# Two graph attention layers: one scaling product and one rounding per head in place of two and two

## The chip, the cores and the metric

The kernel runs on 8 cores of one Trainium2 chip. Each core holds 2 of the 16 graphs and works without the others. The metric is the time on the device in microseconds, that of the slowest core; lower is better.

## The reference, cut to what matters

Two graph attention layers, each with a residual and a layer norm, on 16 graphs of 1024 nodes with 512 features and 8 heads of 64 columns. The second layer has no relu and its own weights; otherwise it is computed alike.

```python
xh = (x @ W).reshape(B, N, H, 64)                    # projection, 8 heads
scores = leaky_relu(a_src[..., :, None] + a_dst[..., None, :] + bias, 0.2)
att = softmax(where(A > 0, scores, -inf), axis=-1)
x = layernorm(x + relu(att @ xh))
```

The leaky relu has two branches, so the exponential of a score is a product of a factor of the row and a factor of the column, one pair of factors where the sum is positive and another where it is negative. The kernel never forms the scores: it needs, for each head, a matrix of 0 and a constant that marks the edges with a positive sum (`pos`), one for the edges with a negative sum (`neg`), and two scaled copies of the projected values, one for either sign.

## The kernel before, in words

A core makes four passes (units): graph 0 and 1 in layer 0, graph 0 and 1 in layer 1. A pass has 8 heads, so there are 32 heads G in all, and each head has 8 iterations `it`, one per tile of 128 nodes. In a head TensorE multiplies 128 x 128 tiles of `pos` and `neg` with the scaled values (`attend`, line 999). While head G runs there, the other engines prepare head G + 1, and between its tiles TensorE projects the values for the next pass. The order of every engine is written out by hand, by tables of slots such as `SIGNS` (line 590) and `EDGES_AT` (line 896); each engine works through its list in order, and semaphores hold it where something isn't ready.

What is prepared for a head, and by whom:

- ScalarE turns rows of sums in PSUM into signs, tile by tile (`sign_tile`, line 489, 1024 elements): tiles 0 and 1 at iteration 0, tile 2 at 2, tiles 3 and 4 at 3, then one at each of 4, 5 and 6. TensorE makes the rows for the head after next at the end of a head (line 972).
- VectorE makes `neg` (line 749) and `pos` (line 756) of two tiles at a time from signs and mask: chunk 0 at iteration 1, chunk 1 at 3, chunk 2 at 4, chunk 3 at 6. Between them it reads the accumulators from PSUM (line 772), combines the head before (lines 782 to 797), adds the residual (lines 807 and 809) and does fills and statistics for the norms.
- POOL multiplies the projected values and a column of ones (65 columns, 8 tiles, 520 elements per partition) by the two factors of a column: `y[:, 0]` for one sign, `y[:, 1]` for the other (`scale_head`, line 398).
- TensorE takes values in fp16, in two parts. ScalarE rounds `y` to the high part (`high_part`, line 497): half 0 at iteration 1, between the signs of tiles 1 and 2, half 1 at iteration 2, behind the sign of tile 2. The rest, `y` less its high part, is the low part: POOL makes it for half 0 (`low_part_v`, line 404), VectorE for half 1 at iteration 4, between `neg` and `pos` of chunk 2 (`low_part_q`, line 762).

There is one `y`, so each half of it is written for head G only when the low part of head G - 1 has read that half: the product of half 0 waits for POOL's own low part, that of half 1 for VectorE's. `y_parts`, `neg` and `pos` have two buffers. TensorE begins a head when both low parts and the chunks of edges are there. POOL's list around a head is: the two products for the next head, low part, then norm factors for the pass before, loads of the adjacency matrix and sums of the projected values (`h_sum`, line 431), where the pass has them.

```python
act.wait_ge(scaled, 2 * G + k + 1)                   # ScalarE, line 494
pool.wait_ge(rounded, 2 * G + 1)                     # POOL, line 402
dve.wait_ge(rounded, 2 * G + 2)                      # VectorE, line 761
```

Of the kernel before, what the change touches and what calls it, by code (L numbers as in the profile page):

```python
# [27 lines left out]
ALU = mybir.AluOpType  # L28
ACT = mybir.ActivationFunctionType
# [6 lines left out]
P = 128  # L36
T = N // P
F = D // P
KD = K + 1
# [30 lines left out]
def gat_two_layers(nc, x, adj, W0, att0, b0, W1, a1, a2, ident_in, select_in, out):  # L70
    ctx = ExitStack()
    with ctx:
# [29 lines left out]
        h_ones = [sb(f"h_ones{q}", [P, T, H, KD], fp32) for q in range(B)]  # L102
# [10 lines left out]
        uvpq = [sb(f"uvpq{q}", [P, 4, T, H], fp32) for q in range(B)]  # L113
# [12 lines left out]
        y = sb("y", [P, 2, T, KD], fp32)  # L126
        y_parts = [sb(f"y_parts{k}", [P, 2, T, PARTS, KD], fp16) for k in range(2)]
# [82 lines left out]
        attended = sem("attended")  # L210
# [7 lines left out]
        rounded = sem("rounded")  # L218
# [12 lines left out]
        lo_q = sem("lo_q")  # L231
# [8 lines left out]
        scaled = sem("scaled")  # L240
        lo_v = sem("lo_v")
# [5 lines left out]
        def wait(eng, s, value):  # L247
            if value > 0:
                eng.wait_ge(s, value)
# [96 lines left out]
        def _(pool):  # L346
# [38 lines left out]
            def scale_head(G):  # L385

                u, h = divmod(G, H)
                q = graph(u)
                if h == 0:
                    pool.wait_ge(factors, u + 1)  # L390
                    pool.wait_ge(low_copied, T * (u + 1))
                    pool.wait_ge(bounds_col, u + 1)
                if h == HEADS_HALF:
                    pool.wait_ge(high_copied, T * (u + 1))
                for k, split in ((0, lo_v), (1, lo_q)):
                    wait(pool, split, G)
                    factor = uvpq[q][:, 2 + k, :, h:h + 1].to_broadcast([P, T, KD])
                    nc.gpsimd.tensor_tensor(y[:, k], h_ones[q][:, :, h, :], factor, ALU.mult).then_inc(scaled, 1)  # L398

            def low_part_v(G):  # L400

                pool.wait_ge(rounded, 2 * G + 1)
                yp = y_parts[G % 2]
                nc.gpsimd.tensor_tensor(yp[:, 0, :, 1, :], y[:, 0], yp[:, 0, :, 0, :], ALU.subtract).then_inc(lo_v, 1)  # L404

# [40 lines left out]
            for u in range(UNITS):  # L446
                prep, ends = u + 1 < UNITS, u > 0
                for h in range(H):
                    G = H * u + h
# [31 lines left out]
        def _(act):  # L481
# [7 lines left out]
                nc.scalar.activation(neg[G % 2][:, t, :], s_ps[:, :], ACT.Sign,  # L489
                                     bias=sd[graph(u)][:, t, H + h:H + h + 1], saturate=False).then_inc(signed, 1)  # L490

            def high_part(G, k):

                act.wait_ge(scaled, 2 * G + k + 1)
                if k == 0:
                    wait(act, attended, T * (G - 1))
                nc.scalar.activation(y_parts[G % 2][:, k, :, 0, :], y[:, k], ACT.Copy).then_inc(rounded, 1)  # L497

            def copy_xT(u, t):
                n = T * u + t  # L500
# [78 lines left out]
            exponentials(0)  # L579
            sign_tile(0, 0)  # L580
            sign_tile(0, 1)
            high_part(0, 0)
            sign_tile(0, 2)
            high_part(0, 1)
            copy_high(0, 6)
            copy_high(0, 7)
            for t in range(3, T - V_SIGNS):
                sign_tile(0, t)

            SIGNS = {0: (0, 1), 2: (2,), 3: (3, 4), 4: (5,), 5: (6,), 6: (7,)}  # L590
            PART = {1: 0, 2: 1}
            for u in range(UNITS):
                prep, ends = u + 1 < UNITS, u > 0
                for h in range(H):
                    G = H * u + h
                    for it in range(T):
# [3 lines left out]
                        if h < H - 1 or prep:  # L600
                            for t in SIGNS.get(it, ()):
                                sign_tile(G + 1, t)
                            if it in PART:
                                high_part(G + 1, PART[it])
                        if ends and job(APPLY, s) is not None:
                            for t in range(PAIR * job(APPLY, s), PAIR * (job(APPLY, s) + 1)):
                                apply_tile(u - 1, t)
# [15 lines left out]
        def _(dve):  # L623
# [134 lines left out]
            def low_part_q(G):  # L758

                yp = y_parts[G % 2]  # L760
                dve.wait_ge(rounded, 2 * G + 2)
                nc.vector.tensor_tensor(yp[:, 1, :, 1, :], y[:, 1], yp[:, 1, :, 0, :], ALU.subtract).then_inc(lo_q, 1)  # L762

            def read_acc(G, it):
# [132 lines left out]
            for u in range(UNITS):  # L897
                prep, ends = u + 1 < UNITS, u > 0
                for h in range(H):
                    G = H * u + h  # L900
                    last = G == HEADS - 1
                    ahead = h < H - 1 or prep
                    for it in range(T):
# [26 lines left out]
                        if u == 0 and job(SCORE_W, s) is not None:  # L930
                            k = job(SCORE_W, s)
# [265 lines left out]
```

## Time and profile before

| | |
|---|---|
| median of 3 runs | 565.21 us (564.73 to 565.96) |
| profiled execution | 564.9 us |
| its span, slowest core (1) | 562.9 us; the other cores 557.7 to 562.3 us |
| busy: VectorE, TensorE, ScalarE, POOL | 88%, 82%, 65%, 40% of the span |

The span runs from the first to the last instruction of the slowest core; the execution's own time is 2.0 us longer. All times in the rows below are from the start of the span of core 1.

### The profile page before, as it was taken

The page shows a single profiled execution, that of the slowest core. Times are in us where ns is not written, and L with a number is a line of the kernel's source. Part 1 is how long each engine was busy: PE and PEld are TensorE (multiplying, and loading weights), DVE is VectorE, ACT ScalarE, POOL GpSimd, SP SyncE. Part 2 cuts the span into 40 slices and gives each one's busy share as a digit, 9 for nine tenths or more (in the row PEclk, how much of TensorE's full clock was granted, in tenths as well). Part 3 has the DMA queues.
Part 4 walks back from the last instruction along what each step waited for, and adds up shares of the span by engine and source line. Part 5 has one row for each costly group of instructions (what it writes and reads, how often), then busy time and mean ns, then how long its engine had stood idle before and what let it go on. Part 6 is the DMA issues. An engine that isn't in the chain of part 4 may idle for free.

```text
span 562.9 us, 20130 instructions; the slowest of 8 cores (557.7 to 562.9 us)
## 1 busy us (share of the span) xinstructions
PE 463.2 (82%) x9086; PEld 418.1 (74%) x9086; DVE 492.9 (88%) x808; ACT 365.0 (65%) x490; POOL 223.2 (40%) x229
## 2 busy tenths in 40 slices
PE   3299597798897989799998988899989896788580
PEld 2287487687796979598887887798879795778580
DVE  1467899999999799989897999998997999999995
ACT  1131668565675767699783769799756779778604
POOL 1012465231312653755221755653215637452203
PEclk9699988998997989799998999899999997889795
DMA  8895051210000000000000000000000001110003
GB/s 174 217 226 78 2 77 24 35 23 2 2 2 2 2 3 3 2 2 2 2 3 2 3 2 2 2 3 3 3 2 2 2 4 76 40 41 2 3 3 149
DMA packets 14821, 17.34 MB, mean 31 GB/s; under 512 B 7056, under 2 KB 8208, under 8 KB 14736
## 3 DMA queue, kind: packets, MB, share of 16 engines
q1 hardware_dynamic: 10720, 11.08, 6.6%
q0 software_dynamic: 2304, 4.20, 5.3%
q8 instruction: 71, 1.16, 0.8%
q10 hardware_dynamic: 1712, 0.79, 0.7%
q14 instruction: 14, 0.11, 0.1%
HBM read 16.06 MB, written 4.19 MB: 36 GB/s over the span
## 4 chain that ended last, share of the span: by engine, by line
DVE 52%; PE 30%; DMA 5%; issue 5%; ACT 5%; POOL 2%; SPq 0%; ACTq 0%; POOLq 0%; DVEq 0%
PE acc L999 15%; DVE neg L749 12%; DVE pos L756 10%; DVE xs L826 5%; PE wide L1047 5%; DVE sums L772 4%; DMA xs<-in_x 4%; ACT neg L489 3%; DVE total L782 3%; PE wide L1035 3%; DVE o L797 3%; DVE y_parts L762 2%; DVE mask L656 2%; DMA adj_rows<-in_adj 2%; DVE xs L809 2%
## 5 line engine op out<-in xcount | busy, mean ns | idle before, releaser
L489 ACT ACTIVATE neg<-s_ps,sd 128x1024 fp8e4<-128x1024 f32 x253 | 267.1, 1120 | 52.3 <-PE s_ps L972 52.3
L999 PE MATMUL acc<-y_parts,pos 128*128 128x65 f16 x4096 | 185.8, 198 | 38.4 <-DVE pos L756 32.0
L999 PEld LDWEIGHTS acc<-y_parts,pos 128*128 128x128 fp8e4 x4096 | 164.1, 101 | 58.0 <-DVE pos L756 35.3
L999 PE MATMUL acc<-y_parts,neg 128*128 128x65 f16 x4096 | 180.6, 197 | 0.0
L999 PEld LDWEIGHTS acc<-y_parts,neg 128*128 128x128 fp8e4 x4096 | 155.6, 100 | 0.0
L398 POOL TENSOR_TENSOR y<-h_ones,uvpq 128x520 f32<-128x520 f32 x64 | 89.7, 1411 | 93.1 <-DVE y_parts L762 78.5
L749 DVE SCALAR_TENSOR_TENSOR neg<-neg,mask 128x512 int32<-128x512 int32 x128 | 107.6, 841 | 11.6 <-ACT neg L489 11.5
L756 DVE TENSOR_TENSOR pos<-neg,mask 128x512 int32<-128x512 int32 x128 | 112.6, 880 | 2.9
L404 POOL TENSOR_TENSOR y_parts<-y,y_parts 128x520 f16<-128x520 f32 x32 | 43.3, 1353 | 64.2 <-ACT y_parts L497 64.2
L772 DVE TENSOR_TENSOR sums<-acc,uvpq 128x390 f32<-128x390 f32 (+1 forms) x97 | 49.0, 505 | 11.7 <-PE acc L999 11.6
L1047 PE MATMUL wide<-weight,xT 128*128 128x272 f32 x192 | 53.3, 424 | 0.0
L1035 PE MATMUL wide<-weight,xT 128*128 128x256 f32 x192 | 51.0, 412 | 0.0
L555 ACT ACTIVATE xs<-xs,shift,rstd 128x512 f32<-128x512 f32 x32 | 24.3, 811 | 31.7 <-POOL shift L416 31.7
L497 ACT ACTIVATE y_parts<-y 128x520 f16<-128x520 f32 x64 | 41.7, 651 | 1.4 <-POOL y L398 1.0
L1047 PEld LDWEIGHTS wide<-weight,xT 128*128 128x128 f32 x192 | 36.7, 201 | 6.7
L1035 PEld LDWEIGHTS wide<-weight,xT 128*128 128x128 f32 x192 | 37.4, 204 | 5.0
L431 POOL TENSOR_TENSOR h_sum<-h_sum,h_ones 128x512 f32<-128x512 f32 x24 | 36.0, 1500 | 6.2 <-ACT h_ones L527 4.6
L411 POOL TENSOR_SCALAR rstd<-mv 128x2 f32<-128x2 f32 x16 | 6.3, 393 | 68.9 <-DVE mv L837 44.3
L826 DVE SCALAR_TENSOR_TENSOR xs<-h_mean,empty,xs 128x512 f32<-128x512 f32 x32 | 32.7, 1025 | 0.1
L350 POOL DMA_DIRECT2D adj_rows<-in_adj x16 | 9.1, 570 | 58.5 <-PE s_ps L1011 38.6
L782 DVE TENSOR_TENSOR total<-sums 128x520 f32<-128x520 f32 (+1 forms) x35 | 27.8, 794 | 0.9
L797 DVE SCALAR_TENSOR_TENSOR o<-total,bound,inv 128x512 f32<-128x512 f32 (+1 forms) x35 | 27.8, 794 | 0.1
(127 smaller groups left out, 432.2 us busy)
## 6 DMA issues: line engine op xcount, KB each, us to landing
xs<-in_x SPq DMA_DIRECT2D x8, 512.0 KB, 12.7
adj_rows<-in_adj POOLq DMA_DIRECT2D x16, 256.0 KB, 7.9
out_x<-xs SPq DMA_DIRECT2D x8, 512.0 KB, 2.8
weight<-in_W SPq DMA_DIRECT2D x8, 128.0 KB, 5.4
weight<-in_W ACTq DMA_DIRECT2D x1, 512.0 KB, 6.2
weight<-in_W SPq DMA_DIRECT2D x1, 512.0 KB, 16.1
att_vec<-in_a SPq DMA_DIRECT2D x2, 256.0 KB, 6.9
att_vec<-in_att ACTq DMA_DIRECT2D x1, 256.0 KB, 17.7
```

The costliest lines, as they stand in the source:

```text
L398: nc.gpsimd.tensor_tensor(y[:, k], h_ones[q][:, :, h, :], factor, ALU.mult).then_inc(scaled, 1)
L404: nc.gpsimd.tensor_tensor(yp[:, 0, :, 1, :], y[:, 0], yp[:, 0, :, 0, :], ALU.subtract).then_inc(lo_v, 1)
L489: nc.scalar.activation(neg[G % 2][:, t, :], s_ps[:, :], ACT.Sign, bias=sd[graph(u)][:, t, H + h:H + h + 1], saturate=False).then_inc(signe ...
L749: nc.vector.scalar_tensor_tensor(n32, n32, SIGN_TO_EDGE, m32, ALU.logical_shift_right, ALU.bitwise_and).then_inc(neg_made, 1)
L756: nc.vector.tensor_tensor(p32, n32, m32, ALU.bitwise_xor).then_inc(edges, 1)
L772: nc.vector.tensor_tensor(sums[G % 2][:, a:b], acc[n % ACCS][:, 0:(b - a) * W2].rearrange("p (t k c) -> p t k c", k=2, c=KD), factor.to_br ...
L782: nc.vector.tensor_tensor(total[:, tiles, :], s[:, tiles, 0, :], s[:, tiles, 1, :], ALU.add)\
L797: nc.vector.scalar_tensor_tensor(o[:, tiles, :], total[:, tiles, 0:K], bound[q][:, 0:1], inv[:, tiles, :].to_broadcast([P, ct, K]), ALU.mu ...
L826: nc.vector.scalar_tensor_tensor(x_t, h_mean[q][:, :], empty[q][:, t, :], x_t, ALU.mult, ALU.add)\
L999: last = nc.tensor.matmul(acc[bank % ACCS][:, at:at + KD], edge[:, t, cols], y_parts[G % 2][:, k, t, part], start=(t == 0 and part == 0), ...
L1035: last = nc.tensor.matmul(high_bank(u, t)[:, 0:HALF], xT_block(u, t, k), weight[layer(u)][:, k, HIGH], start=(k == 0), stop=(k == F - 1))
L1047: last = nc.tensor.matmul(low_bank(u, t)[:, cols], xT_block(u, t, k), weight[layer(u)][:, k, cols], start=(k == 0), stop=(k == F - 1))
```

## The change

POOL waits for both low parts of the head before and then writes both halves of `y` with one product of 1040 elements; the projected values are read twice through a repeated dimension. ScalarE rounds both halves with one instruction, at iteration 2 behind the sign of tile 2; the rounding at iteration 1 is gone. POOL's and VectorE's low parts both wait for this one rounding. The semaphores `scaled` and `rounded` count once per head.

```diff
-                for k, split in ((0, lo_v), (1, lo_q)):
-                    wait(pool, split, G)
-                    factor = uvpq[q][:, 2 + k, :, h:h + 1].to_broadcast([P, T, KD])
-                    nc.gpsimd.tensor_tensor(y[:, k], h_ones[q][:, :, h, :], factor, ALU.mult).then_inc(scaled, 1)
+                wait(pool, lo_v, G)
+                wait(pool, lo_q, G)
+                factor = uvpq[q][:, 2:4, :, h:h + 1].to_broadcast([P, 2, T, KD])
+                h_both = h_ones[q][:, :, h, :].rearrange("p t (a c) -> p a t c", a=1).to_broadcast([P, 2, T, KD])
+                nc.gpsimd.tensor_tensor(y[:, :], h_both, factor, ALU.mult).then_inc(scaled, 1)
...
-                pool.wait_ge(rounded, 2 * G + 1)
+                pool.wait_ge(rounded, G + 1)
...
-            def high_part(G, k):
-
-                act.wait_ge(scaled, 2 * G + k + 1)
-                if k == 0:
-                    wait(act, attended, T * (G - 1))
-                nc.scalar.activation(y_parts[G % 2][:, k, :, 0, :], y[:, k], ACT.Copy).then_inc(rounded, 1)
+            def high_parts(G):
+
+                act.wait_ge(scaled, G + 1)
+                wait(act, attended, T * (G - 1))
+                nc.scalar.activation(y_parts[G % 2][:, :, :, 0, :], y[:, :], ACT.Copy).then_inc(rounded, 1)
...
-            high_part(0, 0)
             sign_tile(0, 2)
-            high_part(0, 1)
+            high_parts(0)
...
-            PART = {1: 0, 2: 1}
+            PARTS_AT = 2
...
-                            if it in PART:
-                                high_part(G + 1, PART[it])
+                            if it == PARTS_AT:
+                                high_parts(G + 1)
...
-                dve.wait_ge(rounded, 2 * G + 2)
+                dve.wait_ge(rounded, G + 1)
```

## Rows read from the trace of the kernel before

**Rows 1.** The page: busy us (share) of each engine; the chain's shares.

```profile
PE 463.2 (82%) x9086; PEld 418.1 (74%) x9086; DVE 492.9 (88%) x808; ACT 365.0 (65%) x490; POOL 223.2 (40%) x229
...
DVE 52%; PE 30%; DMA 5%; issue 5%; ACT 5%; POOL 2%; SPq 0%; ACTq 0%; POOLq 0%; DVEq 0%
```

**Rows 2.** Waits: who waited for whom, us in total, times, longest us.

```profile
POOL y L398 <- DVE y_parts L762: 78.5, 17, 8.3
...
PE acc L999 <- DVE pos L756: 32.0, 16, 2.8
...
ACT y_parts L497 <- POOL y L398: 1.0, 2, 0.7
```

**Rows 3.** Groups by line: shapes, count | busy us, mean ns | idle before.

```profile
L489 ACT ACTIVATE neg<-s_ps,sd 128x1024 fp8e4<-128x1024 f32 x253 | 267.1, 1120 | 52.3 <-PE s_ps L972 52.3
...
L756 DVE TENSOR_TENSOR pos<-neg,mask 128x512 int32<-128x512 int32 x128 | 112.6, 880 | 2.9
...
L398 POOL TENSOR_TENSOR y<-h_ones,uvpq 128x520 f32<-128x520 f32 x64 | 89.7, 1411 | 93.1 <-DVE y_parts L762 78.5 <-DVE uvpq L727 13.6 <-POOL h_ones L379 0.2
...
L497 ACT ACTIVATE y_parts<-y 128x520 f16<-128x520 f32 x64 | 41.7, 651 | 1.4 <-POOL y L398 1.0
```

**Rows 4.** Timeline, 210 to 220 us: start us, us, engine, line, tiles.

```profile
210.95 1.52 POOL L398 TENSOR_TENSOR y<-h_ones,uvpq 128x520 f32<-128x520 f32 x1
...
211.57 1.45 DVE L756 TENSOR_TENSOR pos<-neg,mask 128x512 int32<-128x512 int32 x1
...
214.31 1.45 POOL L398 TENSOR_TENSOR y<-h_ones,uvpq 128x520 f32<-128x520 f32 x1 [1.84 <-DVE y_parts L762]
...
214.75 0.55 DVE L772 TENSOR_TENSOR sums<-acc,uvpq 128x390 f32<-128x390 f32 x1
...
215.23 1.08 DVE L749 SCALAR_TENSOR_TENSOR neg<-neg,mask 128x512 int32<-128x512 int32 x1
...
216.34 0.69 DVE L756 TENSOR_TENSOR pos<-neg,mask 128x512 int32<-128x512 int32 x1
...
219.74 0.64 ACT L497 ACTIVATE y_parts<-y 128x520 f16<-128x520 f32 x1
```

**Rows 5.** Timeline at 62 us: the first head's two products.

```profile
62.02 2.09 POOL L398 TENSOR_TENSOR y<-h_ones,uvpq 128x520 f32<-128x520 f32 x2 [0.18 <-POOL h_ones L379]
```

**Rows 6.** Timeline at 251 us, ScalarE: the two roundings of a head.

```profile
251.16 0.65 ACT L497 ACTIVATE y_parts<-y 128x520 f16<-128x520 f32 x1
...
253.44 0.66 ACT L497 ACTIVATE y_parts<-y 128x520 f16<-128x520 f32 x1
```

**Rows 7.** Timeline, 258 to 263 us: both products behind line 762, and TensorE's next head.

```profile
258.23 0.69 DVE L762 TENSOR_TENSOR y_parts<-y,y_parts 128x520 f16<-128x520 f32 x1
258.32 3.00 POOL L398 TENSOR_TENSOR y<-h_ones,uvpq 128x520 f32<-128x520 f32 x2
...
258.84 1.56 DVE L756 TENSOR_TENSOR pos<-neg,mask 128x512 int32<-128x512 int32 x1
...
260.79 1.08 DVE L749 SCALAR_TENSOR_TENSOR neg<-neg,mask 128x512 int32<-128x512 int32 x1
...
261.91 0.69 DVE L756 TENSOR_TENSOR pos<-neg,mask 128x512 int32<-128x512 int32 x1
...
262.40 0.68 PE L999 MATMUL acc<-y_parts,pos 128*128 128x65 f16 x16
```

**Rows 8.** Timeline at 84 us: two products against one operation of VectorE.

```profile
83.78 2.90 DVE L749 SCALAR_TENSOR_TENSOR neg<-neg,mask 128x512 int32<-128x512 int32 x1
84.00 2.11 POOL L398 TENSOR_TENSOR y<-h_ones,uvpq 128x520 f32<-128x520 f32 x2
```

**Rows 9.** Timeline, 231 to 234 us: both products around a head's last `pos`.

```profile
231.32 3.00 POOL L398 TENSOR_TENSOR y<-h_ones,uvpq 128x520 f32<-128x520 f32 x2
...
231.94 1.44 DVE L756 TENSOR_TENSOR pos<-neg,mask 128x512 int32<-128x512 int32 x1
...
233.44 0.40 PE L999 MATMUL acc<-y_parts,pos 128*128 128x65 f16 x4 [2.77 <-DVE pos L756]
```

## The prediction, made before the changed kernel ran

> **What bounds the kernel now.** I read the page first. VectorE is busy 88% of the span and carries 52% of the chain that ended last, TensorE 82% and 30%, ScalarE 65% and 5%, POOL 40% and 2% [rows 1]. The two engines whose instructions the change merges are therefore not the bound by themselves; what matters is what they do to VectorE. The waits show where the bound passes on: TensorE's matmuls of a head wait for `pos` edges of line 756, 16 times, 32.0 us, at most 2.8 us [rows 2]. A head's matmuls need all four chunks of edges within their first 0.7 us, so the event that opens a head is the last `pos` of that head on VectorE. What lies on VectorE just ahead of it is dear, and what lies earlier in the head is cheap wherever VectorE then idles for a sign tile.
>
> The second reading is the mean against the undisturbed duration. Line 756 takes 880 ns on the average of 128 [rows 3], but 0.69 us at 216.34, where nothing else runs [rows 4]: 24 us of the span are lost in this line alone. The timeline shows to what. A `pos` that starts at 211.57, in the middle of a POOL product (210.95 to 212.47), takes 1.45 us and ends 0.55 us after the product; a `neg` started at 215.23 inside the next product (214.31 to 215.76) takes 1.08 us and also ends 0.55 us after it, while the PSUM read at 214.75 inside the same product keeps its 0.55 us [rows 4]. So a VectorE operation with two SBUF inputs that starts during a POOL product stands still until that product is over. The reverse shows too: with no such neighbour the two products of a head take 2.09 us together, 1.04 us each [rows 5], against a mean of 1411 ns [rows 3].
>
> The Trainium skill says this of the chip in general (SBUF — State Buffer, "SBUF: two separate sides"): POOL and a VectorE operation with two SBUF inputs compete for one port pair, which is an exclusive lock held for the whole instruction. The trace agrees (the 1.45 us above), and by that rule alone a product of twice the length holds the lock twice as long without a break.
>
> **The change part by part.**
>
> *ScalarE.* 64 roundings of 651 ns go and 32 of 1040 elements come. From 520 elements in 651 ns and the sign's 1024 in 1120 ns [rows 3], 1040 are about 1.13 us, so some 32 x (2 x 0.65 - 1.13) = 5 us of work leave ScalarE. Little of it reaches the end, because the merged rounding stands at the place of the second. Where ScalarE has other work and a wait between the two (one at 251.16, the next at 253.44 [rows 6]), the saving falls into that wait, while the second grows by 0.48 us by that slope; I take 0.43 us, as neighbouring activations overlap a little. The sign tiles behind it, and with them the edges, move by that much. ScalarE hardly waits for a product today (twice, 1.0 us in all [rows 2]); with the product ending some 1.04 us later it has about 4 us in most heads (a product that ends at 215.76, its rounding at 219.74 [rows 4]). Without that cover, as in the first head and the last two, the signs come about 1.5 us later, and I count nothing for it, as those heads wait for VectorE anyway.
>
> *POOL's low part.* It is released by the merged rounding, so it starts some 1.5 us later than now. It has time: the second rounding of 253.44 [rows 6] belongs to the head that opens at 262.40 [rows 7]. It still shuts VectorE out for about 0.8 us, at another operation; I take the move as zero, between -0.8 us (it falls beside a bn_stats or a read) and +0.8 us (it leaves such a neighbour).
>
> *POOL's product.* One takes 2.09 us if 1040 elements cost what two of 520 do [rows 5]. It waits for both low parts of the head before. Of 32 heads, 17 now have their second product waiting for the low part of line 762 (78.5 us in all [rows 2]); there the first product ran early, in front of the first edges. In the other 15 the two already run together. Now the bounds for a hold of 2.09 us. From above, a `neg` at 83.78 that met two products in one piece took 2.90 us, 2.2 us more than the 0.69 us of an undisturbed operation of this size [rows 4, 8]. From below, a product beside operations that don't need the port costs nothing. Between them I go by the next operation.
>
> (a) Single product after line 762. The hold grows by 1.04 us; the read inside it was already covered. The example is the `neg` at 215.23, kept until the product from 214.31 is over [rows 4]: it ends 1.04 us later, and so does the last `pos`, of 216.34, behind it. What goes is the early hold (the `pos` of 211.57 loses 0.76 us). That is a gain only where VectorE doesn't idle for a sign tile between the two places.
>
> (b) Both products after line 762 [rows 7]. Today `pos` loses 1.56 - 0.69 = 0.87 us to the first, the read slips in beside the second, and `neg` loses 1.08 - 0.69 = 0.39 us: 1.26 us. In one piece the hold begins at the end of line 762 (258.92) and ends at 261.01; `pos` ends 0.55 us later, at 261.56, having lost 2.03 us, and read and `neg` follow with nothing left to hide. Loss 0.77 us, plus 0.43 us from ScalarE, less the slack at TensorE: it starts the head at 262.40 and the last `pos` ends at 262.60, wanted at some 262.8. I take 0.8 us.
>
> (c) Both products around the last `pos` (231.32): `pos` at 231.94 takes 1.44 us and TensorE has stood 2.77 us for it [rows 9]. It would wait for the whole 2.09 us: +1.04 us.
>
> **The sum.** The four passes of eight heads are read off the timeline (the products of the later three begin at about 190, 311 and 431 us). In each of the two middle passes: the first head, single, +1.04 less part of the early hold, +0.6; the second, where TensorE doesn't wait, 0; the third, case (c), +1.0; two of case (b), +1.6; the sixth, case (a) behind an idle VectorE, +1.0; the last two, VectorE continuous, together +0.5. That is 4.7 us, twice 9.4. In the last pass VectorE is nearly continuous and the early savings count: 0.6 + 0.5 + 1.0 for the first three, about +1.0 for the other five together, 3.1 us. In the first pass masks and the POOL queue's own DMAs space the products out, and pairs already hit one `neg` in one piece [rows 8]; I take 0 (from -2 to +2). In all +12.5 us. The profiled execution took 564.9 us (span 562.9), 0.3 us under the median of 565.2, so 577 us.
>
> The Trainium skill's ScalarE page (ScalarE: Activation LUTs, "What ACT_TABLE_LOAD costs") gives an activation without a pointer 186 ns + 0.833 ns per element: as an estimate 1.05 us for 1040, where the row has 651 ns and the page 619 ns for 520. By it the sum would be about 1 us smaller.
>
> **Rivals.**
>
> *Faster: the early hold was the dear one.* 17 heads lose a stall of 0.76 us in front of the first `neg` and `pos`. If VectorE's order is continuous enough for that to reach the last `pos`, and if of the late 1.04 us some 0.55 us lies beside a PSUM read, each single head gains about 0.25 us and the 15 pairs nothing: 17 x 0.25 = 4 us, 561 us. For it speaks that VectorE is 88% busy; against it that in most heads the read already covers the hold of today and only once, and that TensorE's waits are for the last edges. It decides once reads or statistics cover more than 0.3 us of the added hold.
>
> *No change: the lock is given back inside a long product,* or holds only add up: 64 x 1.04 = 32 x 2.09, so VectorE loses what it lost. 565 us. The `pos` and `neg` kept to the end of a product speak against a break inside one [rows 4].
>
> *A smaller loss:* head starts have slack that the few I traced don't show, and the low part's move pays about half. 570 us.
>
> *A heavier loss: the 1040-element product with its repeated input runs at the disturbed rate,* 2 x 1.41 = 2.82 us. Then another 0.73 us on the 16 heads in which TensorE waits, 577 + 12 = 589 us. A pattern with a third dimension on POOL is not in this trace.
>
> **How the numbers follow.** About 0.2% (1.1 us) is what a measurement of this kernel can tell from no change. Forecast, 573 to 581: 0.50. Smaller loss, 566.5 to 573: 0.16. Heavier, above 581: 0.12. No change: 0.08. Faster: 0.14. Slower is then 0.78. The range 561 to 586 leaves out about half of the heavier and half of the faster case; the likeliest case's own is 573 to 581.
>
> **What would show it.** One POOL product per head of about 2.1 us, near 2.5 us where it waits for a `pos`; 32 roundings of about 1.1 us. The VectorE operation behind line 762 takes 2 us and more, most often a `pos` of about 2.7 us or a `neg` of about 2.1 us; early `neg` and `pos` become shorter. TensorE's waits for line 756 grow by some 10 us, and VectorE's busy time grows. I am wrong if those waits stay or fall, if the product is far from 2.1 us when undisturbed, or if the last `pos` of a head ends no later after its line 762 than today (3.7 us, from 258.92 to 262.60 [rows 7]).

## The result: 2.0% slower, 576.7 us where 577 was forecast

The changed kernel takes 576.7 us (median of 4 runs, 574.78 to 579.16), the kernel before beside it 565.59 us; the ratio is 1.0199, with a 95% interval of 1.0155 to 1.0243. Run again among the experiments it was 1.0221 (1.0174 to 1.0267). The profiled execution took 579.16 us, its slowest core (1) 576.6 us. In some executions part of the cores show a mean granted clock of about 0.88 in place of 0.92 and are about 1% longer, whatever the kernel (e2: 569.0 to 572.6 us beside 563.6 to 564.5 us), so the means over cores below take only those above 0.9.

### The profile page after: what moved, and what is told of

Same layout as the page of the kernel before. It is cut to its first block, busy times and chain, and to the rows that moved or that the text cites. A ratio compares the mean times of both kernels' runs of the same rounds, so it can differ in the third digit from the quotient of the medians.

```text
span 576.6 us, 20090 instructions; the slowest of 8 cores (569.7 to 576.6 us)
## 1 busy us (share of the span) xinstructions
PE 466.0 (81%) x9086; PEld 420.3 (73%) x9086; DVE 495.5 (86%) x808; ACT 361.7 (63%) x458; POOL 199.1 (35%) x197
## 4 chain that ended last, share of the span: by engine, by line
DVE 57%; PE 20%; ACT 9%; issue 5%; DMA 5%; POOL 1%; SPq 0%; ACTq 0%; POOLq 0%; DVEq 0%
DVE neg L748 16%; DVE pos L755 9%; PE acc L998 8%; ACT neg L490 7%; DVE xs L825 6%; DVE sums L771 5%; PE wide L1046 4%; DMA xs<-in_x 3%; PE wide L1034 3%; DVE o L796 3%; DVE total L781 3%; DVE y_parts L761 2%; DVE mask L655 2%; DMA adj_rows<-in_adj 2%; DVE den L784 1%
## 5 line engine op out<-in xcount | busy, mean ns | idle before, releaser
L748 DVE SCALAR_TENSOR_TENSOR neg<-neg,mask 128x512 int32<-128x512 int32 x128 | 122.1, 954 | 14.3 <-ACT neg L490 14.2
L399 POOL TENSOR_TENSOR y<-h_ones,uvpq 128x1040 f32<-128x1040 f32 x32 | 70.3, 2197 | 99.1 <-DVE y_parts L761 85.8
L755 DVE TENSOR_TENSOR pos<-neg,mask 128x512 int32<-128x512 int32 x128 | 101.0, 789 | 2.9
L405 POOL TENSOR_TENSOR y_parts<-y,y_parts 128x520 f16<-128x520 f32 x32 | 38.1, 1191 | 128.8 <-ACT y_parts L497 128.8
L771 DVE TENSOR_TENSOR sums<-acc,uvpq 128x390 f32<-128x390 f32 (+1 forms) x97 | 49.0, 505 | 20.7 <-PE acc L998 20.6
L825 DVE SCALAR_TENSOR_TENSOR xs<-h_mean,empty,xs 128x512 f32<-128x512 f32 x32 | 36.5, 1143 | 0.1
L497 ACT ACTIVATE y_parts<-y 128x1040 f16<-128x1040 f32 x32 | 35.2, 1100 | 2.2 <-POOL y L399 2.2
L527 ACT ACTIVATE h_ones<-wide 128x256 f32<-128x256 f32 x24 | 9.2, 384 | 30.6 <-PE wide L1034 30.4
L971 PE MATMUL s_ps<-sT,select 128*128 128x512 bf16 x64 | 20.3, 401 | 7.8 <-ACT neg L490 7.8
L781 DVE TENSOR_TENSOR total<-sums 128x520 f32<-128x520 f32 (+1 forms) x35 | 25.8, 738 | 0.9
L1023 PE MATMUL misc<-ident,xs 128*128 128x128 f32 x96 | 16.0, 292 | 12.5 <-DVE mask L655 11.0
(127 smaller groups left out, 431.3 us busy)
```

Of the source, the lines that this page charges most:

```text
L399: nc.gpsimd.tensor_tensor(y[:, :], h_both, factor, ALU.mult).then_inc(scaled, 1)
L497: nc.scalar.activation(y_parts[G % 2][:, :, :, 0, :], y[:, :], ACT.Copy).then_inc(rounded, 1)
L748: nc.vector.scalar_tensor_tensor(n32, n32, SIGN_TO_EDGE, m32, ALU.logical_shift_right, ALU.bitwise_and).then_inc(neg_made, 1)
L755: nc.vector.tensor_tensor(p32, n32, m32, ALU.bitwise_xor).then_inc(edges, 1)
L771: nc.vector.tensor_tensor(sums[G % 2][:, a:b], acc[n % ACCS][:, 0:(b - a) * W2].rearrange("p (t k c) -> p t k c", k=2, c=KD), factor.to_br ...
L781: nc.vector.tensor_tensor(total[:, tiles, :], s[:, tiles, 0, :], s[:, tiles, 1, :], ALU.add)\
```

## The profile after

In the changed kernel the lines behind 398 stand one lower or higher: `neg` is line 748, `pos` 755, VectorE's low part 761, the PSUM read 771, the product 399, POOL's low part 405. In the experiments they stand up to two higher than before; go by the tiles.

The page of the changed kernel, busy time of each engine and the shares of the chain that ended last (before: [rows 1]):

```profile
PE 466.0 (81%) x9086; PEld 420.3 (73%) x9086; DVE 495.5 (86%) x808; ACT 361.7 (63%) x458; POOL 199.1 (35%) x197
...
DVE 57%; PE 20%; ACT 9%; issue 5%; DMA 5%; POOL 1%; SPq 0%; ACTq 0%; POOLq 0%; DVEq 0%
```

POOL is busy 24 us less and ScalarE 3 us less; VectorE gains 2.6 us, though the span grew by 13.7 us. The merging removed work and the time went up, so the loss is in waiting; a stall inside an operation of VectorE counts there as busy time. The waits of the changed kernel (who for whom, us in total, times, longest; before: [rows 2]):

```profile
POOL y_parts L405 <- ACT y_parts L497: 128.8, 29, 9.6
POOL y L399 <- DVE y_parts L761: 85.8, 21, 9.1
...
PE acc L998 <- DVE pos L755: 38.4, 20, 3.7
DVE sums L771 <- PE acc L998: 20.6, 11, 4.2
```

Two of these waits before, with the group of `neg`:

```profile
POOL y_parts L404 <- ACT y_parts L497: 64.2, 20, 8.1
...
DVE sums L772 <- PE acc L999: 11.6, 10, 3.0
...
L749 DVE SCALAR_TENSOR_TENSOR neg<-neg,mask 128x512 int32<-128x512 int32 x128 | 107.6, 841 | 11.6 <-ACT neg L489 11.5
```

POOL's low part waits twice as long for its rounding. TensorE waits 6.4 us longer for `pos`, and VectorE, in turn, 9.0 us longer for accumulators. The groups by line (busy us, mean ns | idle before; before: [rows 3]):

```profile
L748 DVE SCALAR_TENSOR_TENSOR neg<-neg,mask 128x512 int32<-128x512 int32 x128 | 122.1, 954 | 14.3 <-ACT neg L490 14.2
L755 DVE TENSOR_TENSOR pos<-neg,mask 128x512 int32<-128x512 int32 x128 | 101.0, 789 | 2.9
...
L399 POOL TENSOR_TENSOR y<-h_ones,uvpq 128x1040 f32<-128x1040 f32 x32 | 70.3, 2197 | 99.1 <-DVE y_parts L761 85.8 <-DVE uvpq L726 13.1 <-POOL h_ones L379 0.2
L405 POOL TENSOR_TENSOR y_parts<-y,y_parts 128x520 f16<-128x520 f32 x32 | 38.1, 1191 | 128.8 <-ACT y_parts L497 128.8
L497 ACT ACTIVATE y_parts<-y 128x1040 f16<-128x1040 f32 x32 | 35.2, 1100 | 2.2 <-POOL y L399 2.2
...
L784 DVE TENSOR_SCALAR den<-total 128x8 f32<-128x8 f32 (+1 forms) x35 | 12.9, 369 | 1.2
```

`pos` became cheaper (880 to 789 ns) and `neg` dearer (841 to 954 ns): the stall changed its place. The timeline of core 1 shows where to (start us, us, engine, line): the first product, which nothing disturbs; a single product of pass 2; then the two cases in which both products came together before, (c) and (b):

```profile
62.35 1.96 POOL L399 TENSOR_TENSOR y<-h_ones,uvpq 128x1040 f32<-128x1040 f32 x1 [0.18 <-POOL h_ones L379]
...
217.25 2.27 POOL L399 TENSOR_TENSOR y<-h_ones,uvpq 128x1040 f32<-128x1040 f32 x1 [3.71 <-DVE y_parts L761]
...
218.11 1.97 DVE L748 SCALAR_TENSOR_TENSOR neg<-neg,mask 128x512 int32<-128x512 int32 x1
...
235.08 2.41 POOL L399 TENSOR_TENSOR y<-h_ones,uvpq 128x1040 f32<-128x1040 f32 x1
235.71 2.33 DVE L755 TENSOR_TENSOR pos<-neg,mask 128x512 int32<-128x512 int32 x1
...
238.10 0.40 PE L998 MATMUL acc<-y_parts,pos 128*128 128x65 f16 x4 [3.66 <-DVE pos L755]
...
263.62 0.69 DVE L761 TENSOR_TENSOR y_parts<-y,y_parts 128x520 f16<-128x520 f32 x1
...
264.23 0.68 DVE L755 TENSOR_TENSOR pos<-neg,mask 128x512 int32<-128x512 int32 x1
264.45 2.28 POOL L399 TENSOR_TENSOR y<-h_ones,uvpq 128x1040 f32<-128x1040 f32 x1 [0.70 <-DVE y_parts L761]
...
264.83 0.55 DVE L771 TENSOR_TENSOR sums<-acc,uvpq 128x390 f32<-128x390 f32 x1
...
265.37 1.91 DVE L748 SCALAR_TENSOR_TENSOR neg<-neg,mask 128x512 int32<-128x512 int32 x1
...
267.31 0.69 DVE L755 TENSOR_TENSOR pos<-neg,mask 128x512 int32<-128x512 int32 x1
```

An undisturbed product takes 1.96 us. The stalled operation still ends about 0.55 us after the product (218.11 + 1.97 = 220.08; the product ends at 219.52), as in [rows 4]. In (c) TensorE waits 3.66 us, 0.89 us more than the 2.77 us of [rows 9]. In the last example, case (b) of the forecast, the operation behind line 761 is not stalled: `pos` starts at 264.23, the product only at 264.45, 0.14 us after the end of line 761, which releases it, and the price falls on the `neg` behind the read. In [rows 7] the first product stood ready while line 762 still ran and took the port ahead of `pos`. The Trainium skill (SBUF — State Buffer, "SBUF: two separate sides") says that of the two engines the one that starts first gets the pair. The two rows, 0.22 us apart, agree with it. [rows 8] seem not to: there the `neg` starts 0.22 us ahead of the products and is stalled all the same. But when it started, POOL was still in another instruction, a load of the adjacency matrix (line 350, from 83.41 us, 0.57 us); what that does to the pair, no run shows.

## Experiments

Each kernel changes one thing in the kernel before or in the changed one. Beside the ratio the table has a second measure, which I added up from each core's trace of one execution: the **loop**, from the matmuls of the first head that need its last `pos` to the same matmuls of the last head; VectorE's busy and idle time within it; and its four passes (heads 0 to 8, 8 to 16, 16 to 24, 24 to 31). These are means over eight cores, but seven in e10, four in e2 and a1 and two in e3. Ratios are to the kernel before run beside each batch (568.6 us beside a1 and e1 to e3, 566.2 us beside e4 to e7, 566.6 us beside e8 to e11); where an expectation is in us, I compare it with the ratio times 565.6 us.

| kernel | ratio to before (95%) | loop | VectorE busy + idle | passes |
|---|---|---|---|---|
| before | 1 | 464.6 | 431.3 + 33.3 | 130.6, 120.3, 119.5, 94.1 |
| changed | 1.0199 (1.0155–1.0243) | 476.0 | 435.8 + 40.2 | 133.5, 123.0, 122.6, 96.9 |
| e1 product only | 1.0097 (1.0070–1.0124) | 471.4 | 435.5 + 35.9 | 130.7, 122.6, 122.4, 95.7 |
| e2 rounding only | 1.0113 (1.0074–1.0153) | 468.6 | 429.3 + 39.4 | 133.9, 121.0, 120.0, 93.7 |
| e3 late pair | 1.0002 (0.9964–1.0040) | 465.1 | 429.9 + 35.2 | 128.6, 120.7, 121.2, 94.6 |
| a1 changed again | 1.0221 (1.0174–1.0267) | 475.8 | 435.5 + 40.3 | 133.3, 122.7, 122.7, 97.1 |
| e4 changed, two `y` | 1.0310 (1.0275–1.0344) | 477.5 | 436.7 + 40.8 | 134.9, 122.8, 124.3, 95.4 |
| e5 before, two `y` | 1.0104 (1.0066–1.0143) | 468.2 | 435.4 + 32.8 | 133.4, 120.6, 119.7, 94.5 |
| e6 rounding earlier | 1.0155 (1.0116–1.0193) | 472.8 | 433.2 + 39.6 | 130.7, 123.7, 122.4, 96.1 |
| e7 e1, low part late | 1.0248 (1.0205–1.0290) | 476.7 | 434.8 + 41.9 | 134.2, 122.9, 123.4, 96.3 |
| e8 changed, sums first | 1.0159 (1.0139–1.0178) | 473.3 | 433.3 + 40.0 | 130.1, 123.3, 122.6, 97.2 |
| e9 before, products behind edges | 0.9980 (0.9960–1.0001) | 461.7 | 433.4 + 28.3 | 129.0, 119.0, 118.8, 94.9 |
| e10 changed, product behind edges | 1.0239 (1.0212–1.0266) | 476.3 | 442.8 + 33.5 | 133.6, 122.1, 123.0, 97.6 |
| e11 e1, product behind edges | 1.0183 (1.0161–1.0205) | 470.4 | 443.1 + 27.3 | 130.1, 120.8, 122.0, 97.4 |

**a1: the changed kernel a second time**, beside e1 to e3.

> The changed kernel once more, on the same chip as the three parts: 576 to 578 us by every theory; the parts are compared with it. By the theory (place) the loss of the product alone and that of the rounding alone add up to this one's within 2 us.

Ratio 1.0221, 578 us; the loop and its passes repeat those of the first execution within 0.3 us.

**e1: the merged product, the two roundings left where they were.**

```diff
+                wait(pool, lo_v, G)
+                wait(pool, lo_q, G)
...
+                nc.gpsimd.tensor_tensor(y[:, :], h_both, factor, ALU.mult).then_inc(scaled, 1)
...
-                act.wait_ge(scaled, 2 * G + k + 1)
+                act.wait_ge(scaled, G + 1)
```

> Only the product is merged; the two roundings stay two, at their old places. Theory (place): the merged product starts behind line 762's low part and keeps VectorE from its next two-input operation there, some 0.9 us later per head than before (2.81 us from the end of that low part to the end of the last pos become 3.69 us), while the early hold that goes was cheap; this is about three quarters of the loss: 573 to 575 us. Rival (rounding): the loss comes from the merged rounding, which delays the later signs and POOL's low part; then this kernel is at 565 to 567 us. Rival (length): a hold in one piece costs, wherever it is; 573 to 575 us too.

Ratio 1.0097, which is 571 us, under the 573 to 575 us of two theories and over the 565 to 567 us of the third; loop +6.8 us. The product alone costs the middle passes nearly what the whole change costs them (+2.3 and +2.9 us, against +2.7 and +3.1), and pass 1 nothing.

**e2: the merged rounding, two products of 520.** The first lines of the edit; the rest of the rounding is as in the change.

```diff
-                act.wait_ge(scaled, 2 * G + k + 1)
-                if k == 0:
-                    wait(act, attended, T * (G - 1))
-                nc.scalar.activation(y_parts[G % 2][:, k, :, 0, :], y[:, k], ACT.Copy).then_inc(rounded, 1)
+                act.wait_ge(scaled, 2 * G + 2)
+                wait(act, attended, T * (G - 1))
+                nc.scalar.activation(y_parts[G % 2][:, :, :, 0, :], y[:, :], ACT.Copy).then_inc(rounded, 1)
...
```

> Only the rounding is merged (at the place of the second); the products stay two of 520, the first early, the second behind line 762. Theory (place): 2 to 3 us are lost, from signs 0.4 us later in heads where ScalarE waits between tile 1 and tile 2: 567 to 569 us. Rival (rounding): 574 us or more. Rival (length): 565 to 566 us.

Ratio 1.0113, which is 572 us, between the expected 567 to 569 and 574 us; loop +4.0 us on four cores, of which 3.3 us are pass 1. So the rounding isn't free, and with e1 the two parts make 6.8 + 4.0 = 10.8 of the change's 11.4 us (by the ratios 0.97 + 1.13 = 2.10% of a1's 2.21%). Not pass by pass, though: in the last pass they make 1.2 of 2.8 us. VectorE's two columns tell the parts apart: e1 adds 4.2 us to its busy time and 2.6 us to its idle time, e2 takes 2.0 us from the busy time and adds 6 us to the idle time. Which step behind the rounding costs, e2 doesn't say; e7 and e8 do.

**e3: two products of 520, both held until both low parts are done.** The place of the merged product without its length in one piece.

```diff
-                for k, split in ((0, lo_v), (1, lo_q)):
-                    wait(pool, split, G)
+                wait(pool, lo_v, G)
+                wait(pool, lo_q, G)
+                for k in range(2):
```

> The kernel before, with the first product held back until both low parts of the head before are there, so that two products of 520 run one behind the other behind line 762; roundings as before. Theory (place): as the kernel with only the product merged, within 1.5 us, 572 to 575 us: being late costs, not being long. Rival (length): the port is free between the two, so VectorE gets in and little is lost: 565 to 568 us. Rival (rounding): 565 to 567 us, since the roundings are as before.

The theory of the place fell: 1.0002, 566 us. In a single head of passes 2 and 3 the stretch from the end of VectorE's low part to the end of the head's last `pos` grew from 2.81 to 3.56 us (3.69 in the changed kernel), and it cost nothing in sum: the stall that is gone from the early edges (0.76 us in the forecast) pays for it. In (c), where both products already came together, the stretch stayed at 4.65 us; the changed kernel has 5.54 us there. So at the same place two pieces are cheaper than one. The ratio is that of nine runs; the loop here is of two cores only. In e1 ScalarE also waits 7.9 us for the longer product, in e3 1.5 to 1.9 us; but of the 6.3 us between the two loops 5.6 us are busy time of VectorE and 0.7 us idle time, so the stalls and not later signs make the difference.

**e4 and e5: two buffers of `y`**, so that the product needn't wait for the low part of line 762 and comes early; e4 in the changed kernel, e5 in the kernel before. Room is made, in both, by one buffer for the means in place of two and by writing the combined values over `total`, with a wait for each. The edit of e4, in part:

```diff
-                wait(pool, lo_v, G)
-                wait(pool, lo_q, G)
+                wait(pool, lo_v, G - 1)
+                wait(pool, lo_q, G - 1)
...
-                nc.gpsimd.tensor_tensor(y[:, :], h_both, factor, ALU.mult).then_inc(scaled, 1)
+                nc.gpsimd.tensor_tensor(ys[G % 2][:, :], h_both, factor, ALU.mult).then_inc(scaled, 1)
...
```

> The change with two buffers for the scaled values, so the merged product waits for the low parts of the head before the last and runs behind POOL's own low part, early in the head; room is made by keeping one buffer of the mean and writing the combined output into the sum's buffer. Theory: the hold behind line 762 goes altogether (from 3.69 us to 2.36 us from the end of that low part to the end of the last pos in the single heads), and a hold of 1.96 us comes early, where part of it is hidden: 0.985 to 1.005 times the kernel before. Rival (length): the long hold costs the same wherever it is: 1.015 to 1.022.

> The kernel before with two buffers for the scaled values (and the same room made as in the merged kernel with two buffers): both products of 520 run early, the roundings are two. Theory: the late hold goes, an early hold of 1.04 us is added to the one there: 0.98 to 1.0 times the kernel before. Rival (length): 0.995 to 1.005, as the holds are as many and as long as before.

Both missed: 1.0310 and 1.0104. Some 4.3 and 3.4 us of it lie ahead of the loop. Of that, 2.5 and 1.9 us fall between the first product and the first head's matmuls, where the products of the second head are now free to start and meet the first head's edges; the rest lies ahead of any product, where the cores of one run differ by 5.4 us (the first product starts at 58.1 to 63.5 us before). Within the loop e4 takes 477.5 - 468.2 = 9.3 us more than e5; if some 4 us of that are the rounding's, as in e2, about 5 us are left for the product in one piece. That is an estimate, as no run has two buffers, one product and two roundings. The forecast's premise, that a hold early in a head is cheap, isn't borne out: in e5 the single heads' stretch fell from 2.81 to 2.40 us and the passes 2 to 4 still take 0.2 to 0.4 us more. And case (b) of the forecast can be seen here, since this product doesn't have to wait for line 762 (timeline of e4, core 7):

```profile
271.32 0.69 DVE L762 TENSOR_TENSOR y_parts<-y,y_parts 128x520 f16<-128x520 f32 x1
271.42 2.42 POOL L399 TENSOR_TENSOR y<-h_ones,uvpq 128x1040 f32<-128x1040 f32 x1
271.93 2.45 DVE L756 TENSOR_TENSOR pos<-neg,mask 128x512 int32<-128x512 int32 x1
```

The product is there while line 762 runs, wins against `pos`, and `pos` takes 2.45 us. On core 1 the stretch of those heads is 4.17 us, against 3.56 to 3.69 us in e5: the forecast's reasoning for one piece holds, but only where the product arrives first.

**e6: the one rounding ahead of the sign of tile 2**, and likewise in the first head.

```diff
-            PARTS_AT = 2
+            PARTS_AT = 1
```

> Both merged as in the change, but the one rounding stands ahead of the sign of tile 2 instead of behind it, so POOL's low part starts about 1 us earlier and the sign of tile 2 about 0.4 us later than before. Theory (two parts): near the product-only kernel, 1.008 to 1.014. Rival (signs): as the change or worse, 1.018 to 1.024, since tile 2's sign is later still than with two roundings.

1.0155, a little over what the theory gave it. The gain is pass 1, which is back at 130.7 us; passes 2 and 3 stay within 0.7 us.

**e7: e1, with POOL's low part waiting for the second rounding.** Neither the signs nor the roundings move; only the low part does.

```diff
-                pool.wait_ge(rounded, 2 * G + 1)
+                pool.wait_ge(rounded, 2 * G + 2)
```

> The kernel with only the product merged, in which POOL's low part waits for the second of the two roundings instead of the first; nothing else differs. Theory (two parts that hide each other's gain): in the product-only kernel the stall that goes from the front of the head pays back part of the late hold; here the low part stands where the first product stood, the front stall is back, and most of the difference to the whole change comes: 2.5 to 5 us above the product-only kernel, 1.015 to 1.02 times the kernel before. Rival (signs): the rest of the loss is the later signs of the merged rounding; then this kernel is within 1.5 us of the product-only kernel, 1.008 to 1.012.

1.0248, over the expected 1.015 to 1.02: the whole loss of the change and more, without ScalarE's saving. Against e1 the loop is 5.3 us longer, 3.5 us of it in pass 1. The waits of e1 and, in the second fence, of e7:

```profile
DVE sums L773 <- PE acc L1000: 15.7, 11, 2.9
```

```profile
POOL y_parts L405 <- ACT y_parts L498: 132.5, 29, 9.6
...
DVE sums L773 <- PE acc L1000: 22.7, 12, 4.1
```

What the merged rounding costs, it thus costs nearly all by the later low part, which the forecast took as zero. The later signs have a small share, seen in the second head of (b): its matmuls come 0.34 us later in the changed kernel, 0.33 us in e2 and 0.34 us in e8, and 0.00 us later in e1, e6 and e7 (means over the cores, pass 2).

**e8: the changed kernel, with two sums of pass 1 (`h_sum`) moved ahead of POOL's low part.**

```diff
+                    if u == 0 and h in (0, 1):
+                        for t in range(T // 2 + 2 * h, T // 2 + 2 * h + 2):
+                            sum_tile(0, t)
...
-                    if u == 0 and h in (0, 1):
-                        for t in range(T // 2 + 2 * h, T // 2 + 2 * h + 2):
-                            sum_tile(0, t)
```

> The changed kernel, with the two sums of the first pass that POOL makes behind its low part (h_sum of heads 0 and 1) moved ahead of the low part. In the profile of the changed kernel the later low part (92.14 us against 87.35 us before) pushed these sums (93.24, 1.64 us, and 95.04, 1.18 us) into a total, a den and a neg of VectorE. Theory (what the first pass loses, it loses through the POOL queue behind the low part): 2 to 3 us of the first pass come back, ratio 1.014 to 1.018 to the kernel before. Rival (it is lost elsewhere in the pass, in ScalarE's order or the masks): 1.020 to 1.023 as the changed kernel.

1.0159, as the theory expected; pass 1 goes from 133.5 to 130.1 us, and the other passes stay within 0.4 us. Three timelines show it. Before, the sums run beside a mask, a product for the weights, a reduction and statistics of VectorE, and `total` and `neg` are undisturbed:

```profile
87.35 1.13 POOL L404 TENSOR_TENSOR y_parts<-y,y_parts 128x520 f16<-128x520 f32 x1 [1.23 <-ACT y_parts L497]
...
88.43 2.28 POOL L431 TENSOR_TENSOR h_sum<-h_sum,h_ones 128x512 f32<-128x512 f32 x1
...
91.99 0.67 DVE L782 TENSOR_TENSOR total<-sums 128x520 f32<-128x520 f32 x1
...
93.04 0.69 DVE L749 SCALAR_TENSOR_TENSOR neg<-neg,mask 128x512 int32<-128x512 int32 x1
```

In the changed kernel the low part waits 5.10 us for the one rounding, the sums wait behind it in POOL's queue, and the three then meet `total`, `den` and `neg`:

```profile
92.14 1.13 POOL L405 TENSOR_TENSOR y_parts<-y,y_parts 128x520 f16<-128x520 f32 x1 [5.10 <-ACT y_parts L497]
92.19 1.65 DVE L781 TENSOR_TENSOR total<-sums 128x520 f32<-128x520 f32 x1
93.23 1.64 POOL L432 TENSOR_TENSOR h_sum<-h_sum,h_ones 128x512 f32<-128x512 f32 x1
93.87 1.03 DVE L784 TENSOR_SCALAR den<-total 128x8 f32<-128x8 f32 x1
...
95.04 1.18 POOL L432 TENSOR_TENSOR h_sum<-h_sum,h_ones 128x512 f32<-128x512 f32 x1 [0.17 <-POOL h_sum L432]
...
95.08 1.69 DVE L748 SCALAR_TENSOR_TENSOR neg<-neg,mask 128x512 int32<-128x512 int32 x1
```

In e8 (core 5) they are over before, and the two are undisturbed again. The sums now hold an earlier operation of VectorE (the product for the weights at 85.91 takes 3.14 us, 1.21 us in the changed kernel), and the pass is 3.4 us shorter all the same:

```profile
88.13 1.97 POOL L432 TENSOR_TENSOR h_sum<-h_sum,h_ones 128x512 f32<-128x512 f32 x1 [0.17 <-POOL h_sum L432]
...
90.18 1.14 POOL L405 TENSOR_TENSOR y_parts<-y,y_parts 128x520 f16<-128x520 f32 x1
...
91.37 0.67 DVE L781 TENSOR_TENSOR total<-sums 128x520 f32<-128x520 f32 x1
...
92.43 0.69 DVE L748 SCALAR_TENSOR_TENSOR neg<-neg,mask 128x512 int32<-128x512 int32 x1
```

**e9, e10, e11: the products held until the last edges of the head before are made**, in the kernel before, the changed kernel and e1, by the same line ahead of the products:

```diff
+                wait(pool, edges, NCHUNK * G)
```

> The kernel before, with both products of 520 held until the last edges of the head before are made, so that no product lies between line 762 and the last pos of a head. Theory (the end of each head's last pos paces the kernel): that stretch shrinks from 2.81 us in single heads, 3.68 us in pairs to about 2.4 us, TensorE's waits for pos fall from 32 to under 20 us, ratio 0.985 to 0.997. Rival (VectorE is the bound all along a head, a hold costs the same wherever it lies): the holds come back at the first neg of the next head, ratio 1.000 to 1.010, with the waits for pos shorter all the same.

> The changed kernel, with the merged product held until the last edges of the head before are made. Theory (the end of each head's last pos paces the kernel, and the change's product costs because it stands between line 762 and that pos): the whole loss beyond the low part's goes, ratio 0.995 to 1.008. Rival (the long hold costs the same wherever it lies): 1.015 to 1.023.

> The merged product with the two roundings at their old places, as in the run with the merged product alone, and the product held until the last edges of the head before are made. Theory (place before the last pos is what costs): ratio 0.990 to 1.003, at least 0.7% under the merged product alone (1.0097). Rival (the length costs the same wherever it lies): 1.006 to 1.013.

e9 fell between its two cases, at 0.998: the loop is 2.9 us shorter and TensorE's waits for `pos` are 20.7 us, but the interval reaches 1.0001. For e10 and e11 the theory of the place fell a second time, 1.0239 and 1.0183, both above the ranges of their rivals too (1.015 to 1.023 and 1.006 to 1.013): in all three kernels the stretch before the last `pos` is 2.4 us in the single heads that had 2.81 us, and the two with the merged product are slow all the same. (e11's loop is only 5.8 us over before; its cores lie far apart, 562.6 to 574.5 us, and the slowest sets the time.) Holding the products back also makes ScalarE wait for them, 19.8 us in e9, 21.6 us in e10 and 42.4 us in e11, against 1.0 us in [rows 2]. That doesn't explain e11: VectorE idles 1.0 us less in it than in e9, and all of the 8.7 us between their loops is busy time. Of the 14.6 us between e9 and e10, 9.4 us are busy time; the other 5.2 us are idle time, and e10 has the later low part as well. What the length in one piece costs is to be seen in two timelines, e9 (core 7) first:

```profile
263.12 0.74 DVE L798 SCALAR_TENSOR_TENSOR o<-total,bound,inv 128x512 f32<-128x512 f32 x1
263.28 2.99 POOL L399 TENSOR_TENSOR y<-h_ones,uvpq 128x520 f32<-128x520 f32 x2 [2.63 <-DVE pos L757]
263.89 1.45 DVE L808 SCALAR_TENSOR_TENSOR xs<-o,xs 128x512 f32<-128x512 f32 x1
265.26 0.41 DVE L773 TENSOR_TENSOR sums<-acc,uvpq 128x260 f32<-128x260 f32 x1
265.71 1.12 DVE L783 TENSOR_TENSOR total<-sums 128x520 f32<-128x520 f32 x1
```

and e10 (core 4):

```profile
268.39 0.75 DVE L797 SCALAR_TENSOR_TENSOR o<-total,bound,inv 128x512 f32<-128x512 f32 x1
268.55 2.40 POOL L400 TENSOR_TENSOR y<-h_ones,uvpq 128x1040 f32<-128x1040 f32 x1 [3.11 <-DVE pos L756]
269.17 2.33 DVE L807 SCALAR_TENSOR_TENSOR xs<-o,xs 128x512 f32<-128x512 f32 x1
271.42 0.42 DVE L772 TENSOR_TENSOR sums<-acc,uvpq 128x260 f32<-128x260 f32 x1
271.87 0.70 DVE L782 TENSOR_TENSOR total<-sums 128x520 f32<-128x520 f32 x1
```

With two pieces the residual waits for the first only, the PSUM read runs beside the second, and `total` pays the rest. With one piece the residual waits for all of it, and the read comes after, with nothing left to hide. From the combination to the end of `total` it is 3.71 us against 4.18 us, 0.47 us more, although POOL itself is done in 2.40 us in place of 2.99 us. In 17 of 30 such stretches the difference is this one; in the others it is smaller or has the other sign, and over all 30 they add up to 7.6 us (means over the cores). VectorE's busy time in the whole loop grows by 9.4 us (e9 to e10) and 9.7 us (e9 to e11).

## Why the forecast came out, and which of its steps failed

The forecast was 564.9 + 12.5 = 577 us. The loop grew by 11.4 us, and the sum is so close by luck, because errors of opposite sign stand in it. By passes, the forecast had 0, 4.7, 4.7 and 3.1 us; the loop has 2.9, 2.7, 3.1 and 2.8 us: 3.6 us too much in the two middle passes, 2.9 us too little in the first.

- **Right: the mechanism.** A product in one piece holds VectorE longer than two, with the same end 0.55 us behind the product. Undisturbed it takes 1.96 us (2.09 forecast), 2.28 and 2.41 us behind an operation of VectorE; the rounding takes 1.10 us (1.13 forecast).
- **(a), size right, place and balance not quite.** The hold of a single head grew by 0.89 us (`neg` 1.08 us in [rows 4], 1.97 us now; 1.04 forecast). But the early hold that goes is worth nearly as much, as e3 shows; "that is a gain only where VectorE doesn't idle" underrated it.
- **(b), failed in the product's part.** Forecast: `pos` behind line 762 loses 2.03 us, and the last `pos` of the head ends 0.77 us later. In fact `pos` isn't touched, `neg` loses 1.91 - 0.69 = 1.22 us in place of the 1.26 us of the two before, and the stretch stays at 3.68 (before) and 3.70 us. The step let the hold begin the moment line 762 ends, with `pos` shut out, as by the first product of [rows 7]. That one needed only POOL's low part and stood ready; the merged one waits for line 762 and comes 0.22 us after `pos`. The other part of (b), 0.43 us from ScalarE, came: the second of the two heads is 0.34 us late in each middle pass, and in the experiments only with the one rounding behind the sign of tile 2 (see e7).
- **(c), right.** The last `pos` takes 2.33 us (1.44 in [rows 9]); the stretch grows from 4.66 to 5.55 us, +0.89 of the 1.04 forecast.
- **POOL's low part, failed.** "I take the move as zero" is the term that was mis-sized: 4.0 us of the loop by e2 (with the later signs), 5.3 us by e7. The argument looked at the low part's own deadline and at its own 0.8 us, and not at what is queued behind it on POOL.
- **Pass 1, failed.** Taken as 0, from -2 to +2; it cost 2.9 us, and e8 gets 3.4 us back. It is the same miss as the step above: the sums behind the low part.
- **What would show it.** `neg` at about 2 us came out, the `pos` of 2.7 us did not. TensorE's waits for `pos` grew by 6.4 us, not by some 10; VectorE's busy time by 2.6 us only. One of the signs of being wrong came true: in the head of [rows 7] the last `pos` ends no later behind the low part than before (3.70 us). That is (b); it was wrong for that case and not for the single heads (2.81 to 3.69 us) or for (c).

Head by head on core 1, the lateness that each head of the middle passes adds at the matmuls that need its last `pos` (after less before, less the same of the head ahead):

| heads of the pass | forecast | pass 2 | pass 3 |
|---|---|---|---|
| first | +0.6 | +0.34 | +0.33 |
| second | 0 | -0.49 | +1.27 |
| third, (c) | +1.0 | +1.71 | +0.73 |
| two of (b) | +1.6 | +0.63 | +1.04 |
| sixth | +1.0 | +0.90 | +0.90 |
| last two | +0.5 | +0.19 | -1.35 |
| sum | 4.7 | 3.28 | 2.92 |

The third and the sixth are where the forecast saw them (the third with the second, +1.2 and +2.0 us together); (b) and the last two make the difference. VectorE's own books say the same of the middle passes: its busy time there is unchanged (108.8 and 108.8 us before, 108.6 and 108.3 us after), and its idle time grows from 11.5 to 14.4 and from 10.7 to 14.3 us. It loses no more to POOL than before, but it loses it later in a head, and then idles.

Of the rivals, the faster one (the early hold is the dear one) had a true half: the early hold is worth what a late one is. It failed on the length in one piece, which costs at each of the three places tried: behind line 762 (e1 against e3), early (e4 against e5, beyond the rounding's part) and behind the last `pos` (e11 against e9). The first rests on two kernels that differ in the product's length alone, the second is an estimate, the third is read from VectorE's busy time. That the lock is given back inside a product is refuted by the stalls, which last until 0.55 us after its end. The heavier rival's product of 2.82 us didn't come (1.96 us undisturbed, 2197 ns in the mean), and the low part's move, which the smaller one counted as a gain, was a loss.

What stays open in part: why the low part's lateness costs passes 2 to 4 another 0.3 to 1.0 us each (e7 less e1). In passes 2 and 3, 0.55 us of it falls on the step to the first head of the next pass, and there too two sums stand behind the low part: in e7 (core 2, the step to pass 3) the first of them stalls the `neg` of chunk 1, which takes 1.67 us; in e1 it comes 1.1 us earlier and that `neg` takes 0.68 us. No run moved the sums there. Also open is whether e9 is faster than the kernel before: its interval just touches 1. No version with the merged product beats the kernel before.

## What to carry to other kernels

Where two engines exclude each other for an instruction's length, count a merged instruction's price on the other engine, not its saving on its own: two short ones let a read slip in beside the second, one long one doesn't. When a wait moves, ask who starts first at the new place (a product released by the instruction ahead of `pos` loses to that `pos`), and list what is queued behind the delayed instruction on its own engine: here that alone was a quarter of the loss.

## What the runs showed of the hardware that I had not expected

- `den`, a TENSOR_SCALAR of 128 x 8 with one tensor input in SBUF, also stalls against POOL: 0.17 us undisturbed, 1.03 us beside an `h_sum`; its mean over 35 went from 214 ns before (line 785) to 369 ns. The `h_sum` ends at 94.87 us, `den` 0.03 us later. The Trainium skill counts operations in a two-port mode among those that compete (SBUF — State Buffer, "SBUF: two separate sides"), with which this agrees if `den` runs in one; no row here shows the mode. The PSUM reads of 0.55 us keep their length inside a product (264.83 above), and so do the BATCH_NORM_STATS2 of 0.68 us (eight lie wholly inside a product in the changed kernel, over all cores).
- The product over 1040 elements with a repeated dimension is not dearer for its pattern: 1.96 us, against 2.09 us for two of 520.
